# The first layer's experts on chosen (token, expert) pairs instead of on all tokens

**Profiler page.** One profiled execution on the slowest core, in us unless ns is written; L12 is line 12 of the kernel. 1 busy time (PEld: TensorE's weight loads), 2 busy tenths in 40 slices (PEclk: granted clock), 3 DMA queues, 4 the chain that ended last, 5 costly groups with the idle time before them and its releaser, 6 DMA issues.

```text
span 1115.2 us, 22454 instructions
## 1 busy us (share of the span) xinstructions
PE 1057.0 (95%) x8905; PEld 934.7 (84%) x8930; DVE 648.6 (58%) x1601; ACT 563.5 (51%) x1261; POOL 34.5 (3%) x79
## 2 busy tenths in 40 slices
PE   8888899999999999998999999999988998999998
PEld 6576689999999999765999999996768996675886
DVE  3498556755656565466555555553767883844322
ACT  0499454545444444444677777674125654432321
POOL 5100100000000000100000000001000001000000
PEclk9989899999999999999999999999989999988999
DMA  6000700201222020004022222200021200024372
GB/s 225 1 4 5 312 1 1 99 26 76 100 99 84 15 100 2 1 1 173 17 77 76 77 76 75 76 1 1 1 114 53 85 1 1 5 33 161 113 265 98
DMA packets 19953, 76.13 MB, mean 68 GB/s; under 512 B 11514, under 2 KB 13048, under 8 KB 14924
## 3 DMA queue, kind: packets, MB, share of 16 engines
q1 hardware_dynamic: 19864, 74.89, 18.3%
HBM read 73.64 MB, written 1.25 MB: 67 GB/s over the span
## 4 chain that ended last, share of the span: by engine, by line
PE 81%; DVE 13%; ACT 3%; issue 3%; DMA 1%; DVEq 0%; ACTq 0%
PE banks L831 28%; PE banks L845 21%; PE banks L1061 4%; PE banks L278 3%; PE banks L327 3%; PE banks L1491 3%; PE banks L1505 2%; PE banks L1078 2%; PE banks L509 2%; DVE hT L639 2%; PE banks L382 1%; PE banks L1608 1%; PE banks L714 1%; PE banks L289 1%; PE banks L356 1%
## 5 line engine op out<-in xcount | busy, mean ns | idle before, releaser
L831 PE MATMUL banks<-parts 128*128 128x304 f32 x2208 | 330.8, 303 | 2.1 <-DVE parts L313 2.0
L831 PEld LDWEIGHTS banks<-parts 128*128 128x128 f32 x2208 | 313.4, 189 | 3.8 <-issue 3.5
L845 PE MATMUL banks<-parts 128*128 128x256 f32 (+1 forms) x1920 | 249.2, 282 | 0.3 <-issue 0.3
L845 PEld LDWEIGHTS banks<-parts 128*128 128x128 f32 (+1 forms) x1920 | 235.8, 184 | 1.7 <-issue 0.8
L954 DVE TENSOR_TENSOR parts<-feat,parts 128x304 fp32r<-128x304 f32 x256 | 116.2, 473 | 105.8 <-ACT parts L905 85.5
L889 ACT ACTIVATE feat<-banks 128x304 f32<-128x304 f32 x112 | 47.5, 425 | 140.9 <-PE banks L831 140.9
L278 PE MATMUL banks<-busy_x,busy_w 128*128 128x512 bf16 x401 | 109.8, 397 | 2.3 <-issue 0.9
L949 DVE TENSOR_TENSOR feat<-banks,feat 128x304 f32<-128x304 f32 x112 | 52.2, 473 | 94.5 <-ACT feat L889 94.5
L904 ACT ACTIVATE feat<-banks,arena 128x304 f32<-128x304 f32 x144 | 74.0, 514 | 34.0 <-PE banks L831 33.9
L880 ACT ACTIVATE parts<-arena 128x256 fp32r<-128x256 f32 x128 | 53.5, 418 | 47.4 <-PE banks L845 39.9
L905 ACT ACTIVATE parts<-banks,arena 128x304 fp32r<-128x304 f32 x144 | 73.1, 507 | 0.0
(11 more groups left out here) (244 smaller groups left out, 1317.7 us busy)
## 6 DMA issues: line engine op xcount, KB each, us to landing
arena<-ffn_dram SPq DMA_DIRECT2D x8, 2688.0 KB, 9.7
arena<-ffn_dram SPq DMA_DIRECT2D x8, 2052.0 KB, 8.5
arena<-ffn_dram SPq DMA_DIRECT2D x8, 1028.0 KB, 5.3
arena<-ffn_dram SPq DMA_DIRECT2D x8, 1024.0 KB, 5.1
arena<-ffn_dram SPq DMA_DIRECT2D x8, 770.0 KB, 4.5
wA<-attn_dram SPq DMA_DIRECT2D x4, 1024.0 KB, 8.0
arena<-patches_dram SPq DMA_DIRECT2D x6, 432.0 KB, 6.3
arena<-mlp_dram SPq DMA_DIRECT2D x1, 2052.0 KB, 7.6
```

Source lines behind the costliest of these rows:

```text
L831: last = pe.matmul(dst[j][:, 0:HT], w[:, k % 2, j * C + c, :], xx[:, c, x], start=(c == 0 and n == 0), stop=(c == C - 1 and n == 2))
L845: last = pe.matmul(y_bank(g), hid[:, k % 2, tile(g)], w[:, k % 2, :], start=(f == 0 and g % 2 == 0 and p == 0), stop=(f == nf - 1 and p == 2),
```

**Timings so far.**

| what | value |
|---|---|
| median of three runs | 1120.7 us |
| profiled execution | 1116.93 us, span 1115.2 us |
| mean granted TensorE clock | 0.975 of full speed |
| PE busy | 1057.0 us (95%) |
| VectorE busy | 648.6 us (58%) |
| ScalarE busy | 563.5 us (51%) |
| GpSimd busy | 34.5 us (3%) |
| chain that ended last | PE 81%, DVE 13%, ACT 3%; line 831 28%, line 845 21% |
| DMA, whole kernel | 76.13 MB, mean 68 GB/s |

**Reference program.**

```python
def _L0_ffn_ref(hidden_states, gate_w, w1, w2, w3):    # E = 8, H = 256, F = 896
    x = hidden_states.reshape(-1, Hd)
    scores = x @ gate_w.T
    mult, idx = _route(scores)          # two best experts of each token and their weights
    g = (jax.nn.one_hot(idx, E, dtype=x.dtype) * mult[..., None]).sum(axis=1)
    h1 = jnp.einsum('th,efh->tef', x, w1)
    h3 = jnp.einsum('th,efh->tef', x, w3)
    inter = jax.nn.silu(h1) * h3 * g[:, :, None]
    y = jnp.einsum('tef,ehf->th', inter, w2)
...
h = h + _L0_ffn_ref(_layernorm(h, axis=-1), L0_ffn_gate_w, L0_ffn_w1, L0_ffn_w2, L0_ffn_w3)
```

**Modification.** The dense stage is replaced. After the routing scores, VectorE and TensorE work out a plan: a slot for each of the 1,216 (token, expert) pairs, grouped by expert in at most 17 tiles of 128 slots (an expert with no full tile still has one), with the owner expert, the token number and the gate of every slot. Empty slots point at 128 spare rows, which are zero at the start. X and H are written to DRAM by row. For each tile GpSimd gathers 128 rows of X by index, TensorE turns them and does up, SiLU-product and down in plain fp32 (no high and low parts), ScalarE scales the result by the gate, and GpSimd stores it back into the rows of H in DRAM with an adding indirect DMA. The owner's matrices are loaded for every tile into one of three buffers, by the expert's number read from SBUF. At the end H is loaded back and its statistics are taken. Semaphores of several layers are merged and counts of the later layers are renumbered; the work of the later layers is not changed.

```diff
+        TS = TILES
+        HALVES = (range(0, 4), range(4, F0))
+        LOW = V[:, :, :].rearrange("p g n -> p (g n)")[:, 0:2 * NT * P].rearrange("p (j n) -> p j n", j=2 * NT)
+        flatO, flatR = (x.rearrange("p g n -> p (g n)") for x in (O, R0))
+        HIGH = flatO[:, 0:2 * NT * 2 * TS].rearrange("p (j n) -> p j n", j=2 * NT)
+        HIT = flatO[:, 340:340 + 2 * NT * TS].rearrange("p (j n) -> p j n", j=2 * NT)
+        XG, YG = (flatO[:, i * 2 * D:(i + 1) * 2 * D].rearrange("p (b n) -> p b n", b=2) for i in (1, 2))
+        XS = flatR[:, 0:2 * C * P].rearrange("p (b c n) -> p b c n", b=2, c=C)
+        SILU = flatR[:, 2 * C * P:2 * C * P + F0 * P]
+        HID = hT[:, :, :].rearrange("p a n -> p (a n)")[:, 0:2 * F0 * P].rearrange("p (b n) -> p b n", b=2)
+        wT = [wE[0], wE[1], arena2[:, 0:EXP0]]
+        in_tile = [sem(f"in_tile{b}") for b in range(3)]
+        in_gather = [sem(f"in_gather{b}") for b in range(2)]
...
+        def plan_vector(v):
+            L = lambda ins: vchain.link(v, ins)
+            tiles, ends, first = plan[:, 0], plan[:, 1], plan[:, 2]
...
+            v.wait_ge(sem("sparse_zero"), 16 * 2)
+            v.wait_ge(sem("sparse_ranks"), 1)
+            L(v.tensor_scalar(tiles, bank[7][:, RANK:RANK + E], 1.0 / P, 0.49609375, ALU.mult, ALU.add))
...
+            v.tensor_scalar(owner_id[0:1, :], owner[0:1, 0, :], E - 1.0, None, ALU.min).then_inc(sem("sparse_owners"), 1)
+            L(v.tensor_tensor(R(9), bank[7][:, COUNT:COUNT + NT * E].rearrange("p (g e) -> p g e", g=NT),
+                              over_groups(first), ALU.add))
...
+            v.tensor_tensor(LOW, ids(P), along(low, P), ALU.is_equal)
+            L(v.tensor_tensor(HIT, ids(TS), along(high, TS), ALU.is_equal))
+            choice_gates_vector(v)
+            v.tensor_tensor(HIGH[:, :, 0:TS], HIT, along(token[:, :], TS), ALU.mult)
+            v.tensor_tensor(HIGH[:, :, TS:2 * TS], HIT, along(r1[:, 4:6].rearrange("p k g -> p (k g)"), TS), ALU.mult)\
+                .then_inc(sem("sparse_places"), 1)
+            v.wait_ge(sem("sparse_mapped"), 1)
+            L(v.tensor_scalar(owner[:, 0, :], bank[6][:, 0:TS], 0.0, nobody[:, 0:1], ALU.is_equal, ALU.mult))
+            v.scalar_tensor_tensor(source[:, :], bank[6][:, 0:TS], -1.0, owner[:, 0, :], ALU.add, ALU.add)\
+                .then_inc(sem("sparse_known"), 1)
+            v.tensor_copy(owner[:, 1, :], bank[6][:, TS:2 * TS]).then_inc(sem("sparse_known"), 1)
+        def plan_tensor(pe):
+            pe.wait_ge(sem("sparse_hot"), 1)
+            for g in range(NT):
+                pe.matmul(bank[7][:, RANK:RANK + E], ones[0:rows_of(g), :], R(2)[0:rows_of(g), g, :],
+                          start=(g == 0), stop=(g == NT - 1))
+            for k in range(NT):
+                last = pe.matmul(bank[7][:, COUNT + k * E:COUNT + NT * E], (ones if k else tri)[:, :],
+                                 R(2)[:, 0:NT - k, :], start=(k == 0), stop=(k == NT - 1))
+            last.then_inc(sem("sparse_ranks"), 1)
+            keep_busy(pe, 4, 26)
+            pe.wait_ge(sem("sparse_places"), 1)
+            for j in range(2 * NT):
+                n = rows_of(j % NT)
+                last = pe.matmul(bank[6][:, 0:2 * TS], LOW[0:n, j, :], HIGH[0:n, j, :],
+                                 start=(j == 0), stop=(j == 2 * NT - 1))
+            last.then_inc(sem("sparse_mapped"), 1)
+            keep_busy(pe, 4, 16)
+        def sparse_tensor(pe):
+            def turn(i):
+                pe.wait_ge(in_gather[i % 2], 16 * (i // 2 + 1))
+                if i >= 2:
+                    pe.wait_ge(sem("sparse_xs"), i - 1)
+                for c in range(C):
+                    last = pe.transpose(bank[6 + i % 2][:, c * P:(c + 1) * P], XG[:, i % 2, c * P:(c + 1) * P], ident[:, :])
+                last.then_inc(sem("sparse_turned"), 1)
+            def up(i, half):
+                if half == 0:
+                    pe.wait_ge(in_tile[i % 3], 16 * (i // 3 + 1))
+                    pe.wait_ge(sem("sparse_xs"), i + 1)
+                if i:
+                    pe.wait_ge(sem("sparse_hidden"), 2 * i + half - 1)
+                w = wT[i % 3][:, 0:2 * C * F0 * P].rearrange("p (j c n) -> p j c n", j=2, c=C)
+                for f in HALVES[half]:
+                    for j in range(2):
+                        for c in range(C):
+                            last = pe.matmul(bank[2 * half + j][:, f % 4 * P:(f % 4 + 1) * P],
+                                             w[:, j, c, f * P:(f + 1) * P], XS[:, i % 2, c, :],
+                                             start=(c == 0), stop=(c == C - 1))
+                last.then_inc(sem("sparse_up"), 1)
+            def down(i):
+                pe.wait_ge(sem("sparse_hidden"), 2 * i + 2)
+                if i >= 2:
+                    pe.wait_ge(sem("sparse_out"), i - 1)
+                w = wT[i % 3][:, 2 * C * F0 * P:EXP0].rearrange("p (f n) -> p f n", f=F0)
+                for f in range(F0):
+                    last = pe.matmul(bank[4 + i % 2][:, 0:D], HID[:, i % 2, f * P:(f + 1) * P], w[:, f, :],
+                                     start=(f == 0), stop=(f == F0 - 1))
+                last.then_inc(sem("sparse_down"), 1)
+            for i in range(2):
+                turn(i)
+            for half in range(2):
+                up(0, half)
+            for i in range(TS):
+                if i + 2 < TS:
+                    turn(i + 2)
+                if i + 1 < TS:
+                    up(i + 1, 0)
+                down(i)
+                if i + 1 < TS:
+                    up(i + 1, 1)
+        def sparse_scalar(a):
+            def turned_rows(i):
+                a.wait_ge(sem("sparse_turned"), i + 1)
+                if i >= 2:
+                    a.wait_ge(sem("sparse_up"), 2 * i - 2)
+                a.activation(XS[:, i % 2], bank[6 + i % 2][:, 0:C * P].rearrange("p (c n) -> p c n", c=C), ACT.Copy)\
+                    .then_inc(sem("sparse_xs"), 1)
+            def silu(i, half):
+                at = half_cols(half)
+                a.wait_ge(sem("sparse_up"), 2 * i + half + 1)
+                if i:
+                    a.wait_ge(sem("sparse_hidden"), 2 * i + half - 1)
+                a.activation(SILU[:, at], bank[2 * half][:, 0:at.stop - at.start], ACT.Silu)\
+                    .then_inc(sem("sparse_silu"), 1)
+            def out(i):
+                if i == 0:
+                    a.wait_ge(sem("sparse_known"), 2)
+                a.wait_ge(sem("sparse_down"), i + 1)
+                if i >= 2:
+                    a.wait_ge(sem("sparse_added"), 16 * (i - 1))
+                a.activation(YG[:, i % 2, :], bank[4 + i % 2][:, 0:D], ACT.Copy, scale=owner[:, 1, i:i + 1])\
+                    .then_inc(sem("sparse_out"), 1)
+            for i in range(2):
+                turned_rows(i)
+            for half in range(2):
+                silu(0, half)
+            for i in range(TS):
+                if i + 2 < TS:
+                    turned_rows(i + 2)
+                if i + 1 < TS:
+                    silu(i + 1, 0)
+                out(i)
+                if i + 1 < TS:
+                    silu(i + 1, 1)
+        def sparse_vector(v):
+            for i in range(TS):
+                for half in range(2):
+                    at = half_cols(half)
+                    v.wait_ge(sem("sparse_silu"), 2 * i + half + 1)
+                    if i >= 2:
+                        v.wait_ge(sem("sparse_down"), i - 1)
+                    v.tensor_tensor(HID[:, i % 2, at], bank[2 * half + 1][:, 0:at.stop - at.start], SILU[:, at], ALU.mult)\
+                        .then_inc(sem("sparse_hidden"), 1)
+            for g in range(NT):
+                v.wait_ge(sem("sparse_back"), 16 * NT)
+                stats_vector(v, H, g)
+        def sparse_pool(p):
+            def gather(i):
+                p.indirect_dma_start(XG[:, i % 2, :], None, x_rows[:, :], bass.IndirectOffsetOnAxis(ap=source[:, i:i + 1], axis=0))\
+                    .then_inc(in_gather[i % 2], 16)
+            p.wait_ge(sem("sparse_known"), 2)
+            p.wait_ge(sem("sparse_rows"), 16 * 4)
+            p.wait_ge(sem("sparse_zero"), 16 * 2)
+            for i in range(2):
+                gather(i)
+            for i in range(TS):
+                if i + 2 < TS:
+                    p.wait_ge(sem("sparse_turned"), i + 1)
+                    gather(i + 2)
+                p.wait_ge(sem("sparse_out"), i + 1)
+                if i:
+                    p.wait_ge(sem("sparse_added"), 16 * i)
+                p.indirect_dma_start(h_rows[:, :], bass.IndirectOffsetOnAxis(ap=source[:, i:i + 1], axis=0), YG[:, i % 2, :],
+                                     None, compute_op=ALU.add).then_inc(sem("sparse_added"), 16)
+        def sparse_sync(sp):
+            whole = (NT - 1) * P
+            sp.wait_ge(normed, norm_count("L0f_", NT))
+            for rows_out, x in ((x_rows, X), (h_rows, H)):
```

(171 more changed lines are left out.)

171 lines of the change are left out of this document (75 added, 96 removed).

**Forecast.** The prediction took TensorE to bound the dense stage and an uncovered gather to pace the new tiles; 190 + 9 + 16 x 15 + 11 = 450 us instead of 466.8 saves 17 us, giving 1104 us, range 1050 to 1152.

**Outcome.** Slower: a run takes 6.1% more time than it did.

The kernel takes 1188.2 us (median of four runs, 1184.66 to 1189.84) against 1119.1 for the kernel before on the same chip: ratio 1.061, 95% interval 1.057 to 1.065. It is slower; 1104 was predicted, with a range of 1050 to 1152.

The account below looks back on a forecast made before the run.

Parts of the forecast that it names:

- 17 us of gain in the stage: Whole replaced stage: the next layer would turn near 450 us instead of 466.8, so 17 us are saved.
- the pitch of the tiles: Tile loop, one tile to the next: 0.45 + 3.5 + 3.0 + about 8 = 15 us; 17 tiles 255 us.
- the way from the down product to the next turn: Between tiles: eviction, two index-driven issues and the gather, with matrices streaming, estimated at 7 to 9 us.
- The turn and the half up product: TensorE after each gather: 0.45 us for the turn and 3.5 us for the first half of the up product.
- The rival: Each gather waits for the 9.7 us matrix load beside it: pitch 18 us, kernel about 1152 us; slower overall 0.36.
- The work of a tile: TensorE's products and turn for 128 chosen pairs: 28 x 0.22 + 7 x 0.43 + 0.45 = 9.6 us.
- The matrix load: DMA load of one tile's 2,688 KB of matrices, put at 9.7 us.
- That the gather would not be covered: GpSimd stores a tile before the gather three tiles further, leaving only 2.6 us of TensorE work to cover it.
- The way from the MLP to the first tile's product: Choice and plan: some 45 VectorE steps of at least 0.2 us and two groups of counting products; first tile near 190 us.
- The tail from the last down product: After the last product: store, reload of five tiles of rows and statistics, about 11 us.
- the next layer's turn: Start of the next layer's transposes: near 190 + 9 + 16 x 15 + 11 = 450 us, instead of 466.8.
- the first tile: Start of the tile loop, after choice and plan: near 190 us.

**Why the prediction was wrong.**

The prediction said 1104 us, 17 us of gain in the stage; measured were 1188.2 us against 1119.1 for the kernel before, with 60.0 us lost in the stage. The pitch below is the time from one tile of 128 pairs to the next.

- **Main cause.** The gather of a tile's rows was exposed on all tiles but the third. From the fourth on, GpSimd issued it only after the down product of three tiles back. The same down product released a 2,688 KB load of matrices, both shared the DMA engines, and TensorE, with 2.8 us of work left, stood still for 8.1 to 9.1 us and then began the next products at half clock (a granted clock of 0.50). With the load alone released later, the gather landed in 2.8 us in place of 8.3 and the kernel took 1097.6 us; with the gather alone issued a tile earlier it took 1026.1 us, though a gather still needed 7.0 us, and the stage fell from 368.7 to 216.0 us (308.7 in the kernel before).
- **The step that failed** is the pitch of the tiles: 0.45 for the turn + 3.5 for half an up product + 3.0 for a down product + about 8 for the way from the down product to the next turn = 15 us. Measured were 0.69 + 5.57 + 3.04 + 11.2 = 20.5 us. Two terms were wrong. The way to the next turn took 3.2 us more: 0.5 for ScalarE's copy out of PSUM, 1.6 for the issue of the store, 8.4 from the gather's issue to its landing and 0.7 between them. The turn and the half up product took 2.3 us more because the granted clock fell to 0.50 in the wait; the prediction took their durations from rows at a granted clock of 1.00 and asked nowhere what an idle TensorE does to them. With TensorE multiplying constants during the wait the half up product took 3.57 us and the pitch was 18.0 us.
- **The rival was named and priced too low.** The prediction's strongest way to the other side was a gather that waits until the load beside it is over, with a pitch of 18 us and 1152 us. That is what the trace shows: on each of the 14 tiles from the fourth on the gather landed 0.5 to 0.6 us after the load. 18 us is the pitch of the run with the wait filled, in which the clock holds (1145.1 us for the kernel); the clock made it 20.5 and the kernel 1188.2. The profile before could not decide how long the gather takes under a load: its 128 KB transfer of 2.0 us ran with nothing beside it.
- **What the free gather costs.** Without a load beside it a gather landed in 2.7 to 2.8 us, not far from the 2.0 us of the plain transfer. The Trainium skill, DMA: Bandwidth & Descriptors, "Anatomy of one DMA — SWDGE (gpsimd) path", gives a fixed 2.0 us plus bytes over 436 GB/s for a DMA issued from GpSimd, an estimate of 2.3 us for 128 KB; the traces' 2.7 agrees roughly, and their 8.3 beside a load shows what that sum leaves out.
- **Sharing.** A gather from GpSimd's queue was held up by a load from SyncE's queue: 8.3 us with it, 2.8 without. The Trainium skill, DMA: Bandwidth & Descriptors, "Issuing engines are not separate DMA queues", says that all of them run on the same 16 DMA engines and interleave; the traces agree. How they share is open. With the gather issued a tile earlier it went out 2.0 to 4.5 us behind its load, took 5.8 to 8.5 us, as a rule the less the later it went out, and landed 0.4 to 1.3 us after the load, as if it waited for the load's end. But the first gather of the stage landed at 194.8 us, while a load issued at 181.6 went on until 196.7, so it did not wait for all that was under way. No run had a smaller load.
- **What was right.** The work of a tile was put at 9.6 us of TensorE; with the gather out of the way the pitch was 9.4 us at a granted clock of 1.00. The matrix load was put at 9.7 us and took 9.8. That the gather would not be covered, and why (GpSimd's order), was right. The way from the MLP to the first tile's product was 38.6 us (158.8 to 197.4), 5.6 us more than the 33 that the prediction implies: the first two gathers, too, shared the engines with the loads of tiles 1 and 2, and took 7.5 and 8.2 us, and TensorE waited 4.9 and 1.4 us for them. The tail from the last down product (515.3) to the next layer's turn (528.6) was 13.3 us where 11 were said.

The error adds up: the next layer's turn was forecast at 450 us and came at 528.6. The tiles took 317.9 us (197.4 to 515.3) where 9 + 16 x 15 = 249 were said, 68.9 more; the first tile came 7.4 us later than 190, 1.8 of them because this execution reached the stage later; the tail took 2.3 us more. 68.9 + 7.4 + 2.3 = 78.6.

**What to carry to other kernels.**

When a small transfer stands between two products, price it with what its own release starts beside it: here one event released a 2,688 KB load, a store and the 128 KB gather that TensorE needed first, and the small one took 8.3 us in place of 2.8. Look at how much work lies between the issue of a transfer and its use, in the program order of the engine that issues it: moving the gather ahead of the store, one tile earlier, changed no work and turned a loss of 6% into a gain of 8%. And add to every exposed wait of TensorE what the clock takes from the products behind it, here 2.3 us after each wait of about 8.5.

**What the hardware showed that was not expected.**

- After 8.6 us of idle TensorE the granted clock was 0.50, and 56% more time went into the next 32 instructions (5.57 against 3.57 us); after waits of 2.7 to 2.9 us they still took 4.6 to 6.2 us, so the shorter wait did not save the clock.
- An adding store of 128 rows cost GpSimd 1.6 us to issue and a gather 1.0 us. The store landed 3.8 us after its issue with no load beside it and 9.9 us with one, much as the gather's 2.8 became 8.3. The loads felt it little: 9.4 us in the median with the small transfers out of their way, 9.8 with them.
